# Attention with q and k split in two fp32r parts, 32 stack rows a head, instead of three bf16 parts in 64 rows

## The diff under test

q and k are split in two parts, both fp32r (a rounded f32 that TensorE reads as f32-sized data): high part and rest. A head's stack has 32 rows: 24 rows of products, 2 rows for the negative maximum, 5 rows in which a code of the patch (two ones of five) masks. Four heads go into one 128-row transpose, so a tile needs 4 f32 transposes instead of 8 bf16 ones, and their copies have 512 f32 columns instead of 1024 bf16 ones. The score matmuls have 32 contraction rows in fp32r instead of 64 in bf16. Head h of a unit now sits in row group 2u or 2u+1, so a unit's value matmuls write two of the four 32-row groups of a PSUM bank, before all four. In stage 4 the small corner mask of four 128-row matmul columns for unequal tiles goes into a stack row. In stage 1 ScalarE, not VectorE, copies the projections out of PSUM, after the first exponential of the batch before.

```diff
 VS = 32
-ST = 64
-MASKED = slice(51, 58)
-SPLIT_Q = ((0, 3), (3, 2), (5, 1))
-SPLIT_K = ((0, 0, 2, 3), (0, 5, 1, 1), (1, 1, 2, 3), (2, 2, 1, 1))
+ST = 32
+CH = P // ST
+SHIFT = slice(3 * HD, 3 * HD + 2)
+CODE = 5
+MASKED = slice(3 * HD + 2, 3 * HD + 2 + CODE)
 SCALE = float(HD) ** -0.5
 
 
...
-            v.memset(net.qs[:, :, :, :, MASKED].rearrange("p b t h s -> p (b t h) s"), 0.0)
+            corner_mask(net, dve)
         self.spread.wait(dve, 0)
...
@@ -1566,42 +1566,31 @@
 
         def project(n, b, tt, chain):
 
-            dve.wait_ge(self.proj.sem, self.proj.at(n, tt + 1))
-            main, shifted = net.bank[4], net.bank[5]
             if self.rel:
-                chain(v.tensor_tensor(net.qk[:, tt, :], main[:, 0:2 * D], net.add_far[:, 0:2 * D], ALU.add))
+                dve.wait_ge(self.proj.sem, self.proj.at(n, tt + 1))
+                main, shifted = net.bank[4], net.bank[5]
+                two = lambda c: c.rearrange("p (i d) -> p i d", i=2)
+                chain(v.tensor_tensor(net.qk[:, :, tt, :], two(main[:, 0:2 * D]), two(net.add_far[:, 0:2 * D]), ALU.add))
                 chain(v.tensor_tensor(net.v[:, b, tt, :], main[:, 2 * D:3 * D], net.add_far[:, 2 * D:3 * D], ALU.add))
                 chain(v.tensor_tensor(net.kv2[:, b, tt, 0, :], main[:, D:3 * D], net.add_self[:, :], ALU.add))
                 v.tensor_tensor(net.kv2[:, b, tt, 1, :], shifted[:, 0:2 * D], net.add_prev[:, :],
                                 ALU.add).then_inc(self.proj_read.sem, 1)
-            else:
-                chain(v.tensor_copy(net.qk[:, tt, :], main[:, 0:2 * D]))
-                v.tensor_copy(net.v[:, b, tt, :], main[:, 2 * D:3 * D]).then_inc(self.proj_read.sem, 1)
 
         def split(n, b, chain, between=lambda: None, then=lambda: None):
 
             dve.wait_ge(self.proj_read.sem, self.proj_read.at(n, 2))
-            chain.then_wait(v.tensor_copy(net.part[:, 0], net.qk[:, :, :]))
-            chain.then_wait(v.tensor_tensor(net.rest[:, :, :], net.qk[:, :, :], net.part[:, 0], ALU.subtract))
+            heads = lambda c: c.rearrange("p t (h d) -> p (t h) d", d=HD)
+            slots = lambda c: c.rearrange("p t h (s d) -> p (t h) s d", d=HD)
+            q, k = heads(net.qk[:, 0]), heads(net.qk[:, 1])
+            qs, ks = (slots(c[:, :, :, 0:3 * HD]) for c in (net.qs_rounded[:, b], net.ks_rounded))
+            twice = [P, TPB * H, 2, HD]
+            chain(v.tensor_copy(qs[:, :, 0:2, :], q.unsqueeze(2).to_broadcast(twice)))
+            chain.then_wait(v.tensor_copy(ks[:, :, 0:3:2, :], k.unsqueeze(2).to_broadcast(twice)))
             between()
-            chain.then_wait(v.tensor_copy(net.part[:, 1], net.rest[:, :, :]))
-            chain.then_wait(v.tensor_tensor(net.rest[:, :, :], net.rest[:, :, :], net.part[:, 1], ALU.subtract))
-            v.tensor_copy(net.part[:, 2], net.rest[:, :, :]).then_inc(self.parts.sem, 1)
+            v.memset(net.qs[:, b, :, :, SHIFT].rearrange("p t h s -> p (t h) s"), 0.0)
+            v.tensor_tensor(qs[:, :, 2, :], q, qs[:, :, 0, :], ALU.subtract)
+            v.tensor_tensor(ks[:, :, 1, :], k, ks[:, :, 0, :], ALU.subtract).then_inc(self.stacks.sem, 1)
             then()
-            dve.wait_ge(self.parts.sem, self.parts.at(n, 1))
-
-            v.memset(net.qs[:, b, :, :, 48:51], 0.0)
-            for tt in range(TPB):
-                slots = net.qs[:, b, tt, :, 0:48].rearrange("p h (s d) -> p h s d", d=HD)
-                for i, (first, many) in enumerate(SPLIT_Q):
-                    q = net.part[:, i, tt, 0:D].rearrange("p (h d) -> p h d", d=HD).unsqueeze(2)
-                    v.tensor_copy(slots[:, :, first:first + many, :], q.to_broadcast([P, H, many, HD]))
-                slots = net.ks[:, tt, :, 0:48].rearrange("p h (s d) -> p h s d", d=HD)
-                for i, first, many, step in SPLIT_K:
-                    k = net.part[:, i, tt, D:2 * D].rearrange("p (h d) -> p h d", d=HD).unsqueeze(2)
-                    ins = v.tensor_copy(slots[:, :, first:first + (many - 1) * step + 1:step, :],
-                                        k.to_broadcast([P, H, many, HD]))
-            ins.then_inc(self.stacks.sem, 1)
 
         def special_scores(n, b, chain):
 
...
@@ -1636,8 +1625,8 @@
         def largest(n, a):
             qt, kt, u = self.units[a]
             dve.wait_ge(self.a_scored.sem, self.a_scored.at(n, a + 1))
-            out = net.mx[:, int(kt != qt), qt, :].rearrange("p (j r) -> p r j", r=2)[:, :, 4 * u:4 * u + 4]
-            v.reduce_max(out, net.scores[:, 0].rearrange("p r (j k) -> p r j k", j=4), AX.X).then_inc(self.amax.sem, 1)
+            out = net.mx[:, int(kt != qt), qt, :].rearrange("p (c r) -> p r c", r=CH)[:, 2 * u:2 * u + 2, :]
+            v.reduce_max(out, net.scores[:, 0].rearrange("p r (c k) -> p r c k", c=CH), AX.X).then_inc(self.amax.sem, 1)
 
         def maximum(n, b, chain):
             dve.wait_ge(self.amax.sem, self.amax.at(n, len(self.units)))
@@ -1651,12 +1640,9 @@
                 chain.then_wait(v.tensor_scalar(m, m, net.short_row[:, :], None, ALU.max))
             chain.then_wait(v.tensor_scalar(net.mneg[:, :, :], m, -1.0, None, ALU.mult))
 
-            mrow = [net.qs[:, b, :, :, 48 + i] for i in range(3)]
-            chain.then_wait(v.tensor_copy(mrow[0], net.mneg[:, :, :]))
-            chain.then_wait(v.tensor_tensor(net.mrest[:, :, :], net.mneg[:, :, :], mrow[0], ALU.subtract))
-            chain.then_wait(v.tensor_copy(mrow[1], net.mrest[:, :, :]))
-            chain.then_wait(v.tensor_tensor(net.mrest[:, :, :], net.mrest[:, :, :], mrow[1], ALU.subtract))
-            v.tensor_copy(mrow[2], net.mrest[:, :, :]).then_inc(self.mparts.sem, 1)
+            high, low = (net.qs_rounded[:, b, :, :, SHIFT.start + i] for i in range(2))
+            chain.then_wait(v.tensor_copy(high, net.mneg[:, :, :]))
+            v.tensor_tensor(low, net.mneg[:, :, :], high, ALU.subtract).then_inc(self.mparts.sem, 1)
             if self.rel:
                 ins = v.tensor_tensor(sp, sp, net.mneg[:, :, :].unsqueeze(2).to_broadcast([P, TPB, 2, H]), ALU.add)
             else:
@@ -1818,12 +1804,23 @@
             for g in groups:
                 dst = (net.qT[:, 0], net.kT[:, b, 0], net.qT[:, 1], net.kT[:, b, 1])[g]
                 act.wait_ge(self.stackT.sem, self.stackT.at(n, g + 1))
-                nc.scalar.copy(dst.rearrange("p j t -> p (j t)"), net.bankb[4 + g % 2]).then_inc(self.qkT.sem, 1)
+                nc.scalar.copy(dst.rearrange("p j t -> p (j t)"), net.bank[4 + g % 2]).then_inc(self.qkT.sem, 1)
+
+        def projected(n, b, tt):
+
+            act.wait_ge(self.proj.sem, self.proj.at(n, tt + 1))
+            if tt == 0 and n:
+                act.wait_ge(self.stacks.sem, self.stacks.at(n - 1, 1))
+            if tt == 0 and n >= 2:
+                act.wait_ge(self.vready.sem, self.vready.at(n - 2, 1))
+            main = net.bank[4]
+            nc.scalar.copy(net.qk[:, :, tt, :], main[:, 0:2 * D].rearrange("p (i d) -> p i d", i=2))
+            nc.scalar.copy(net.v[:, b, tt, :], main[:, 2 * D:3 * D]).then_inc(self.proj_read.sem, 1)
 
         def shifted_queries(n):
             for tt in range(TPB):
                 act.wait_ge(self.stackTm.sem, self.stackTm.at(n, tt + 1))
-                nc.scalar.copy(net.qTm[:, tt].rearrange("p j t -> p (j t)"), net.bankb[6 + tt]
+                nc.scalar.copy(net.qTm[:, tt].rearrange("p j t -> p (j t)"), net.bank[6 + tt]
                                ).then_inc(self.qTb.sem, 1)
 
         def special(n, b):
...
@@ -1851,9 +1850,14 @@
             act.wait_ge(self.oT_psum.sem, self.oT_psum.at(n, 1))
             self.permute(nc.scalar.copy, net.oT[:, :], net.bank[5][:, S:2 * S], back=True).then_inc(self.oT.sem, 1)
 
+        def project(n, b):
+            for tt in range(0 if self.rel else TPB):
+                projected(n, b, tt)
+
...
@@ -1865,7 +1869,7 @@
                 turned(n - 1)
             if with_front:
                 normed(n + 2)
-            exponentials(n)
+            exponentials(n, (lambda: project(n + 2, b)) if with_front else (lambda: None))
             if with_front:
                 stacked(n + 2, b, range(4))
...
@@ -1890,18 +1894,14 @@
 
         def score(slot, left, right, u, mask):
 
-            for r in range(2 if mask else 0):
-                bank = net.scores[:, slot, r, :]
-                cols, m = mask
-                out = bank.rearrange("p (j k) -> p j k", j=4)[:, :, cols]
-                mm(out, net.identb[:, :], m.unsqueeze(1).to_broadcast([P, 4, m.shape[1]]), start=True, stop=False,
-                   skip_group_check=True)
-            for jj in range(4):
+            for r in range(2 if mask is not None else 0):
+                mm(net.scores[:, slot, r, :], net.identb[:, :], mask.unsqueeze(1).to_broadcast([P, CH, P]), start=True,
+                   stop=False, skip_group_check=True)
+            for c in range(CH):
                 for r in range(2):
-                    rows = slice(64 * r, 64 * r + 64)
```

(117 more changed lines are left out.)

## What the kernel has to compute

```python
x = x + 0.5 * _L0_ffn_ref(_layernorm(x), ...)   # stage 0, expert choice
x = x + _L0_attn_ref(_layernorm(x), ...)        # stage 1, patched attention
x = x + 0.5 * _L0_ffn_ref(_layernorm(x), ...)   # stage 2
x = x + 0.5 * _L1_ffn_ref(_layernorm(x), ...)   # stage 3, top-2 of 8 experts
x = x + _L1_attn_ref(_layernorm(x), ...)        # stage 4, relative attention
x = x + 0.5 * _L1_ffn_ref(_layernorm(x), ...)   # stage 5

# _L0_attn_ref, per patch of 40 tokens
dots = jnp.einsum('brhsd,brhtd->brhst', q, k) * scale
out = jnp.einsum('brhst,brhtd->brhsd', jax.nn.softmax(dots, axis=-1), v)

# _L1_attn_ref
scores = jnp.einsum('bhqd,bhkd->bhqk', Qh, Kh)
scores = (scores + jnp.einsum('bhqd,qkd->bhqk', Qh, rel_k_table[idx])) / scale
attn = jax.nn.softmax(jnp.where(causal, scores, -1e9), axis=-1)
out = jnp.einsum('bhqk,bhkd->bhqd', attn, Vh) + jnp.einsum('bhqk,qkd->bhqd', attn, rel_v_table[idx])
```

## The kernel as it stood

| | before |
|---|---|
| time, median of 3 runs | 1058.31 us (1058.27 to 1059.66) |
| span of the profiled execution | 1063.0 us |
| PE busy | 873.6 us (82%) |
| DVE busy | 694.0 us (65%) |
| ACT busy | 458.6 us (43%) |
| POOL busy | 305.7 us (29%) |
| row maxima, L1640 | 80 of 1222 ns, first at 166.2 us, last at 840.8 us |
| chain that ended last | PE 58%, DVE 27%, ACT 10% |

### Profiler output for the unedited kernel

The page is one execution under the profiler, slowest core; times in us unless marked ns, Lnnn a source line. Parts: engine busy times, 40 slices in busy tenths (PEclk is TensorE's granted clock), DMA queues, the critical chain, the costliest instruction groups (busy, mean ns, idle before and its releaser), DMA issues.

```text
span 1063.0 us, 21960 instructions
## 1 busy us (share of the span) xinstructions
PE 873.6 (82%) x7943; PEld 683.9 (64%) x7943; DVE 694.0 (65%) x2164; ACT 458.6 (43%) x807; POOL 305.7 (29%) x391
## 2 busy tenths in 40 slices
PE   2899946767679899799999935788888769999996
PEld 1788824444458788688888822444444448988885
DVE  5687557788875777684444448788888648644444
ACT  1333304666653335434554401455555533354542
POOL 5572001001405237305666301000000010266641
PEclk9999975899998999889999966889899967999998
DMA  8800000000000001001111020000000000011113
GB/s 238 260 2 1 1 1 1 2 2 2 2 2 2 1 2 31 10 2 34 44 44 44 17 79 1 1 2 2 1 2 1 2 20 21 18 46 43 46 28 121
DMA packets 27734, 31.26 MB, mean 29 GB/s; under 512 B 5999, under 2 KB 20214, under 8 KB 27632
## 3 DMA queue, kind: packets, MB, share of 16 engines
q1 hardware_dynamic: 22640, 20.55, 6.5%
q0 software_dynamic: 4992, 9.32, 3.2%
HBM read 22.51 MB, written 8.26 MB: 29 GB/s over the span
## 4 chain that ended last, share of the span: by engine, by line
PE 58%; DVE 27%; ACT 10%; issue 4%; DMA 1%; POOL 0%; DVEq 0%; SPq 0%; POOLq 0%; ACTq 0%
PE bank L1420 8%; PE banks0to L823 5%; PE banks0to L1382 5%; DVE score_max L1640 5%; PE banks0to L1383 4%; PE banks0to L1384 4%; PE banks0to L831 4%; PE bank L1406 4%; PE bank L842 3%; PE bank L1917 3%; ACT stacks_and_choice L1826 2%; PE banks0to L1897 2%; PE banks0to L1902 2%; ACT hidden L1821 2%; DVE expert_sum L566 2%
## 5 line engine op out<-in xcount | busy, mean ns | idle before, releaser
L1090 DVE TENSOR_TENSOR hidden<-silu_gate,banks0to 128x512 f32<-128x512 f32 x110 | 75.6, 687 | 143.0 <-PE banks0to L1384 141.5
L1839 ACT ACTIVATE normed_T<-banks0to 128x1024 f32<-128x1024 f32 x80 | 82.4, 1030 | 103.9 <-PE banks0to L1902 103.6
L1311 ACT COPY hidden<-bank 128x512 f32<-128x512 f32 x110 | 64.5, 586 | 131.9 <-PE bank L1406 131.9
L1420 PE MATMUL bank<-l_w,hidden 128*128 (+1 forms) x880 | 117.4, 277 | 2.7 <-ACT hidden L1311 2.7
L1420 PEld LDWEIGHTS bank<-l_w,hidden 128*128 128x128 f32 x880 | 109.5, 193 | 13.0 <-ACT hidden L1311 3.7
L1640 DVE TENSOR_REDUCE score_max<-banks0to 128x8 f32<-128x1024 f32 x80 | 97.8, 1222 | 19.6 <-PE banks0to L1902 17.5
L1273 POOL DMA_INDIRECT stacks_and_choice<-l_ffn_normed,v_tokens x78 | 75.6, 969 | 109.6 <-DVE v_tokens L1260 85.6
L1285 POOL DMA_INDIRECT l_ffn_results<-normed_T,v_tokens x78 | 78.3, 1004 | 74.3 <-DVE normed_T L1111 43.8
L566 DVE SCALAR_TENSOR_TENSOR expert_sum<-bank,gate,expert_sum 128x128 f32<-128x128 f32 x224 | 63.0, 344 | 47.9 <-PE bank L842 45.9
L197 POOL TENSOR_TENSOR ln_rstd<-ln_var_eps,minus_half 128x4 f32<-128x4 f32 x24 | 25.5, 1061 | 235.6 <-DVE ln_var_eps L190 235.6
L1305 ACT ACTIVATE silu_gate<-banks0to 128x512 f32<-128x512 f32 x110 | 65.8, 598 | 41.1 <-PE banks0to L1384 39.0
(11 more groups left out here) (281 smaller groups left out, 1907.7 us busy)
## 6 DMA issues: line engine op xcount, KB each, us to landing
l_w<-in_L_ffn_w_e SPq DMA_DIRECT2D x2, 2048.0 KB, 13.4
stacks_and_choice<-l_ffn_results SPq DMA_DIRECT2D x8, 512.0 KB, 5.4
l_w<-in_L_ffn_w SPq DMA_DIRECT2D x1, 2048.0 KB, 10.0
l_ffn_normed<-stacks_and_choice SPq DMA_DIRECT2D x7, 256.0 KB, 2.3
stacks_and_choice<-l_ffn_normed,v_tokens POOLq DMA_INDIRECT x78, 2.5
l_ffn_results<-normed_T,v_tokens POOLq DMA_INDIRECT x78, 2.3
x_tokens<-in_L_attn_x SPq DMA_DIRECT2D x4, 256.0 KB, 3.7
out_x<-x_tokens SPq DMA_DIRECT2D x4, 256.0 KB, 2.3
```

The costliest lines, as they stand in the source:

```text
L1090: v.tensor_tensor(net.hidden[:, i % 2, :], net.sil[:, i % 2, :], net.bank[2 + i % 2], ALU.mult).then_inc(self.gated.sem, 1)
L1420: ins = mm(net.bank[5 + i % 2][:, 0:D], net.hiddenT[:, i % 2, f, :], w2, start=(f == 0), stop=(f == FT - 1))
L1839: nc.scalar.activation(net.pT[:, i % 2, :, :], net.scores[:, 1], ACT.Exp).then_inc(self.exps.sem, 1)
```

## A guess before measuring

No single engine bounded the attention stages; VectorE's and ScalarE's stack work stood on the chain. Net savings of 1.7 and 1.4 us a batch over eight batches each gave 25 us, say 20 after waits: 1038 us, range 1008 to 1066.

## Timing with the edit

The edit saved 1.0% of the run time.

| | before | after |
|---|---|---|
| time, median of 4 runs | 1058.68 us (1058.27 to 1059.66) | 1049.76 us (1042.87 to 1053.48) |
| ratio of the times | | 0.990 (0.988 to 0.993) |
| span of the profiled execution | 1063.0 us | 1041.0 us |
| PE / DVE / ACT busy | 873.6 / 694.0 / 458.6 us | 923.8 / 634.0 / 431.7 us |
| row maxima: idle of DVE before them | 19.6 us | 54.0 us |

The change made the kernel 8.9 us faster; 20 were forecast.

A forecast was written before the change was run, and what follows sets the result against it.

The forecast's parts named there:

- the split: VectorE's split of q and k in the attention stages: of 4.4 us a batch in the chain, 2.2 us expected left.
- the parts of the maximum: VectorE's work on the row maxima in the attention stages: 0.7 us a batch saved.
- Neither stage has one bound: Stage 1: VectorE busy 12.2 of 15 us, TensorE 10.5; stage 4: both 17.3 of 20; a batch 17.3 and about 24.5 us.
- a stack copy: ScalarE's copy of a turned stack: from 1.02 to about 0.6 us at half the columns, 2.5 us less over six.
- TensorE's additions: Per batch in stages 1 and 4: score matmuls add 3.0 and 4.4 us, value matmuls over two row groups 1.2 and 1.8.
- the dropped corner masks: Stage 4: leaving out these masks gives TensorE 0.5 us a batch back.
- about two thirds of this falls on the path: Share of TensorE's added work that lengthens a batch: with the masks' return, 2.8 us in stage 1 and 3.6 in stage 4.
- a net of 1.7 us a batch: Stage 1: about 4.5 us a batch saved on the path against 2.8 us added by TensorE.
- The way to a slower kernel: fp32r matmuls of 128 columns at f32 pace or TensorE bounding stage 4: 2 us a batch more there, 1072 us; slower 0.21.
- nothing won in stage 1: Part of the slower case: stage 1 gains nothing while stage 4 takes 2 us a batch more, 1072 us.
- eight full batches: Multiplier of the net per batch, 1.7 us in stage 1 and 1.4 in stage 4, in each stage: 25 us less.

## Review

### Why the prediction was right about the direction and too high in size

The main cause of the gain is the shorter work of VectorE and ScalarE on the stacks. In stage 1 a chain of these two engines set a batch (VectorE busy 15.6 of 17.4 us, TensorE idle 5.1), and with q and k in two parts a batch fell from 17.37 to 15.42 us at full clock. Giving the projections' copies to ScalarE had no part in it: alone in the kernel before it left the time at 1058.9 us against 1058.8, and taken out of the changed kernel it left 1047.8 against 1049.6. How the rest is shared between the split, the parts of the maximum and the stack copies was not separated.

The main cause of the small size is that TensorE's added work filled its idle time, in both attention stages. In a batch of stage 4 TensorE was idle for 4.7 us before and took on about that much: the batch did not get shorter, 25.05 to 25.38 us, though VectorE had 3.1 us less to do in it and ScalarE 2.2. Two prices make up the added work.

The first is the price of the score matmuls in fp32r: eight of them cost 0.50 to 0.59 us, where bf16 needs 0.32 with the same 32 rows. With the same stacks in bf16 the kernel took 1001.6 us, 48 less. That is more than what fp32r had added, since the bf16 stacks also halve the price of the transposes (four take 0.23 us against 0.44 to 0.49), which had stayed in sum where it was (48 short ones before, 24 long ones after the change). The weight loads took 94 ns in bf16 and 185 in fp32r. The Trainium skill, "TensorE: Matmul & The Clock Gate", in the part on weight-path performance modes, says that the fast weight load is on for 128 weights of a type other than FP32. The two load times agree with that if fp32r counts as FP32 there; no run here separates the load from the stream of the matmul itself, so which of the two holds the call is open.

The second is the new order of heads, in which a unit's value matmuls write two of the four row groups of a bank. They rose from 0.58 to 1.01 us a unit. Spread over four groups again, with all else as changed, they cost 0.57; a batch fell by 1.2 us in stage 1 and by 1.3 in stage 4, and the kernel took 1042.5 us, 7 less. In the profile of that kernel three batches of stage 4, at granted clocks of 0.62 to 0.77, took 13.8 us more than at full clock or close to it, which took much of the gain back. Its heads come out in another order, so it is no finished kernel. The two-group order put alone into the kernel before cost 6 us. The Trainium skill, "TensorEngine Tiling (Array Packing)", under key properties, says that different tiles can load and multiply in parallel. The prices for four and for two tiles agree with that; no run here shows the loads and matmuls of two tiles at the same time.

Point by point:

- Neither stage has one bound, and VectorE's split, its writes of the maxima and ScalarE's stack copies stand on the chain: right for before. A 1.7 us longer TensorE in the kernel before left a batch of stage 1 at 17.37 us, and a 2.5 us longer one moved a batch of stage 4 by 0.58. The batch of stage 4 was put at 24.5 us; at full clock it is 25.05.
- The savings were sized well or low: a stack copy was forecast at 0.6 us and took 0.59; the parts of the maximum saved 0.7 us, as forecast; the split was forecast to have 2.2 us left, and its four steps take 1.6.
- TensorE's additions were sized well in sum. Stage 1: scores were forecast at 3.0 us more a batch and rose by about 1.8 (four calls alone at 0.59, four in pairs at 0.52, against 0.33), values at 1.2 and rose by 1.7; 3.5 for 4.2. Stage 4: about 2.9 and 2.5, 5.4 for 6.2, of which the dropped corner masks gave 0.6 back, forecast at 0.5.
- The step that failed is "about two thirds of this falls on the path", a share taken from the old chain. It put the net of a batch of stage 4 at 1.4 us less; the batch got 0.3 us longer, because TensorE came to set it (busy 24.5 of 25.4 us). The numbers of before could have told: in the stretch of 20 us of stage 4, TensorE was idle for 2.7, which is about 3.4 a batch, and the forecast gave it 5.7 more to do. VectorE's idle time before the row maxima rose from 19.6 to 54.0 us.
- In stage 1 a net of 1.7 us a batch was forecast and 1.95 came. That is near by luck: not the forecast sum but TensorE's own work sets the 15.4 us, of which it is idle for 0.15.
- The way to a slower kernel was named rightly in that TensorE became the bound of stage 4, and its price was not: a third of a microsecond a batch and not 2. Its other half, nothing won in stage 1, did not come, and whether fp32r runs at f32 pace at 128 columns stays open, since no run has these matmuls in f32.
- The sum took eight full batches in each stage. Between the eight additions of a stage to x lie only four steady distances in stage 1 and five in stage 4; the rest is the filling and draining of the pipeline, which no term of the sum had.

From one profile of the kernel before and two of the changed one, in us between VectorE's additions of an attention stage's output to x:

| stretch | before | changed | changed, second profile |
|---|---|---|---|
| start to the first addition of stage 1 | 205.4 | 199.0 | 200.4 |
| four steady batches | 70.1 | 61.9 | 61.9 |
| three more additions | 42.3 | 43.4 | 48.7 |
| to the first addition of stage 4 | 383.8 | 375.1 | 376.7 |
| seven more additions | 166.1 | 165.0 | 164.9 |
| to the end | 195.3 | 196.6 | 196.6 |

The steady batches of stage 1 gave 8 us. Filling the pipelines, from VectorE's first normalised pair of tiles of a stage to the first addition, gave as much or more: in stage 1 it took 57.6 us before and 51.9 in both profiles after, in stage 4 74.1 before and 68.8 and 70.2 after, in all 10 to 11 us less. Against this, the three additions that drain stage 1 took 1 to 6 us more; the 5.3 us between the two profiles there stand at granted clocks of 0.94 and 0.67. In stage 4 the seven distances gained 1 us only because the kernel before had two of its batches at a lower clock, 4.4 us longer; without these 4.4 us they would have lost 3.

### What to carry to other kernels

When a change takes work from two engines and gives some to a third, add up what the third engine then has to do in one round of the pipeline: that sum is a floor, and a share "on the path" taken from the old chain says nothing once the floor is reached. The engine's idle time in a round, 4.7 us here, is the room it has. Count the steady rounds (four and five here, not eight) and give the filling of the pipeline a term of its own: it gave 10 us here. Fewer stack rows are no gain for TensorE by themselves; look at the matmul's price by type and at how many row groups of a PSUM bank neighbouring instructions write. Moving a copy to an idler engine pays only if it leaves the chain, not if it just changes hands within it.

### What the runs showed of the hardware

- Per column, fp32r costs much the same at both lengths: 0.23 us from start to start for one 128x512 matmul in the expert stages of the kernel before, which is 0.45 ns a column, and 0.50 to 0.59 us for eight 32x128 ones in two row groups, 0.49 to 0.58 ns a column. In bf16 these eight take 0.32 us, 0.32 ns a column, and the same with 32 contraction rows as with 64; a 128x512 one in bf16 (the causal masks of the kernel before) takes 0.22 to 0.31 us. So it is in the short matmuls of two row groups that bf16 is ahead.
- 16 f32 instructions of 32 output rows take 0.57 us over four row groups of a PSUM bank and 1.00 us over two, in both kernels.
- The mean granted clock of an execution varies by a per cent or more and the time with it, loosely. Of 19 runs of the kernel before, the three at a mean of 0.927 took 1054.2 to 1055.4 us and the two at 0.917 took 1060.8 and 1063.0, but two at 0.925 took 1058.3 and 1062.1. At clocks of 0.87 and 0.88, a batch of stage 4 of the kernel before grew by 1.9 and 2.5 us; at 0.77, one of the kernel with values over four groups grew by 5.2 us.
